# Row maxima turned in 32x32 blocks on VectorE, the first key tile's sums moved behind the third score, undivided value groups in the steps without maxima

**Profiler page.** The page is one execution under the profiler, slowest core; times in us unless marked ns, Lnnn a source line. Parts: engine busy times, 40 slices in busy tenths (PEclk is TensorE's granted clock), DMA queues, the critical chain, the costliest instruction groups (busy, mean ns, idle before and its releaser), DMA issues.

```text
span 354.7 us, 5892 instructions
## 1 busy us (share of the span) xinstructions
PE 338.1 (95%) x2076; PEld 170.1 (48%) x2077; DVE 218.3 (62%) x272; ACT 193.6 (55%) x362; POOL 107.2 (30%) x128
## 2 busy tenths in 40 slices
PE   6999998989999999999999989999999999999994
PEld 2564464443333333333333323336666666666783
DVE  6456599789999999999999960733612111121123
ACT  1474112467888888888888978891222222222200
POOL 7109954618752210606030050323500000000062
PEclk9999999999999999999999999999999999999999
DMA  7746517464370965000220004604111111101034
GB/s 225 249 146 164 106 58 228 126 148 83 91 212 17 423 273 181 4 2 2 72 109 3 3 0 190 272 2 148 36 38 48 41 54 36 59 30 44 15 106 146
DMA packets 18726, 37.14 MB, mean 105 GB/s; under 512 B 3301, under 2 KB 11109, under 8 KB 17541
## 3 DMA queue, kind: packets, MB, share of 16 engines
q1 hardware_dynamic: 14448, 30.03, 26.7%
q0 software_dynamic: 1264, 4.06, 3.8%
q10 hardware_dynamic: 2992, 2.75, 2.3%
HBM read 26.39 MB, written 10.22 MB: 103 GB/s over the span
## 4 chain that ended last, share of the span: by engine, by line
PE 55%; issue 24%; DVE 7%; POOL 5%; ACT 4%; DMA 3%; POOLq 0%; SPq 0%; DVEq 0%
PE ps L1150 21%; PE ps L1168 19%; PE ps L986 6%; DVE negmax L631 3%; ACT probs L522 2%; PE ps L1049 2%; POOL work L948 2%; POOL resid L941 1%; DMA work<-sorted_y,dest_i 1%; ACT resid L522 1%; PE ps L1243 1%; PE ps L1028 1%; PE ps L973 1%; DVE den L686 1%; DMA resid<-x 1%
## 5 line engine op out<-in xcount | busy, mean ns | idle before, releaser
L631 DVE TENSOR_REDUCE negmax<-ps 128x1 f32<-128x1024 f32 x128 | 153.6, 1222 | 21.0 <-PE ps L1049 20.6
L522 ACT ACTIVATE probs<-ps 128x512 f32<-128x512 f32 x172 | 92.9, 600 | 15.3 <-PE ps L1150 10.8
L1150 PE MATMUL ps<-stacks 50*128 50x512 f32 x256 | 93.5, 445 | 3.5 <-DVE negmax L631 1.3
L1049 PE MATMUL ps<-stacks 48*128 48x512 f32 x256 | 85.3, 445 | 0.0
L1150 PEld LDWEIGHTS ps<-stacks 50*128 50x128 f32 x256 | 38.5, 184 | 59.0 <-ACT probs L522 33.1
L1243 PE MATMUL ps<-arena,v_ones 128*128 x120 | 54.1, 593 | 0.0
L1168 PE MATMUL ps<-probs,v_ones 128*32 128x256 f32 (+1 forms) x640 | 53.2, 407 | 0.9 <-ACT work L534 0.7
L522 ACT ACTIVATE resid<-ps 128x512 f32<-128x512 f32 x84 | 45.8, 598 | 8.9 <-PE ps L1150 7.5
L747 DVE COPY v_ones<-ps 128x256 f32<-128x256 f32 x15 | 6.4, 425 | 66.7 <-PE ps L1219 66.7
L1049 PEld LDWEIGHTS ps<-stacks 48*128 48x128 f32 x256 | 35.5, 184 | 9.3 <-issue 4.5
L986 PE MATMUL ps<-work 128*128 128x512 f32 x64 | 33.5, 640 | 0.9 <-ACT probs L505 0.9
(11 more groups left out here) (137 smaller groups left out, 318.6 us busy)
## 6 DMA issues: line engine op xcount, KB each, us to landing
arena<-gate_up SPq DMA_DIRECT2D x8, 1024.0 KB, 7.0
arena<-down SPq DMA_DIRECT2D x8, 512.0 KB, 9.0
parts_k<-parts SPq DMA_DIRECT2D x8, 256.0 KB
parts_q<-parts SPq DMA_DIRECT2D x8, 256.0 KB
sorted_x<-den POOLq DMA_DIRECT2D x1, 1920.0 KB, 8.4
tile_x<-sorted_x SPq DMA_DIRECT2D x15, 128.0 KB, 2.0
sorted_y<-probs ACTq DMA_DIRECT2D x15, 128.0 KB, 1.7
stacks<-parts_k SPq DMA_DIRECT2D x6, 256.0 KB, 4.3
```

The costliest lines, as they stand in the source:

```text
L522: nc.scalar.activation(probs_of[step % 3][:, j, :], ps[:, ring_bank(e), :], ACT.Exp, scale=HD ** -0.5).then_inc(ring_read, 1)
L631: nc.vector.tensor_reduce(negmax[:, c, side, 4 * jj + qt:4 * jj + qt + 1], ps[:, 2 + 2 * (i % 2):4 + 2 * (i % 2), :], AX.XY, ALU.max, nega ...
L1049: last = pe.matmul(ps[:, 2 + 2 * (n % 2) + kh, :], q_stack[rows, g, c, jj, qt * P:(qt + 1) * P], k_stack[rows, g, jj, kh * HALF:(kh + 1) * ...
L1150: pe.matmul(ps[:, ring_bank(e), :], k_stack[rows, g, j % SLOTS, kt * P:(kt + 1) * P], q_stack[rows, g, c, j % SLOTS, :], start=True, stop= ...
```

**Old kernel.**

| what | before |
|---|---|
| median time (lowest to highest of 3) | 356.72 us (356.58 to 373.01) |
| profiled execution, its span | 356.55 us, 354.7 us |
| PE, DVE, ACT, POOL busy, share of the span | 95%, 62%, 55%, 30% |
| granted TensorE clock | 0.998 of full speed |
| a block of the score stage, 123.7 to 144.1 us: PE, DVE, ACT busy | 20.00, 19.33, 17.89 us |
| steps without maxima and the rest of that stage, 205.4 to 237.8 us: PE, ACT busy | 31.11, 27.95 us |
| the list of waits: first scores for the DMA of the maxima; wide ring for the last maximum | 0.7 us; 1.3 us |

**Reference program.**

```python
xn = layernorm(x)                                   # x: 1 x 1024 x 256
q = concat(q_half, rotary(q_half)); k = concat(k_half, rotary(k_half))
scores = einsum('bhqd,bhkd->bhqk', q, k) / sqrt(16)
attn = softmax(scores) @ v
shared = (silu(xn @ gate) * (xn @ up)) @ down
routed = one of 8 experts per token, scaled by a sigmoid of its logit
out = x + attn @ Wo.T + bo + shared + routed
```

**Change tried.** The maxima and their remainders now fill a tile of 128x32, which VectorE transposes in 32x32 blocks into another tile; TensorE's transpose, its place in the score ring and ScalarE's copy go. As a block transpose leaves the four query quarters on four bands of 32 partitions, SyncE loads each side with four DMAs instead of one. VectorE's turn stands behind three more maxima. The first key tile's value product (already undivided, all 512 queries) moves from behind the second score to behind the third, with its wait for the accumulator copy. In the steps without maxima, and in the two last ones, a value product of 512 queries takes the place of two of 256. The wide ring waits for all maxima but the last.

```diff
 def score_no(m, kt, j):
-    return GH * (NT * m + kt) + j + min(m, 2 * NG - 1) + (kt > 5 and m < 2 * NG - 1)
+    return GH * (NT * m + kt) + j
...
             def negmax_load(m, g, c):
-                if m == 0:
-                    sp.wait_ge(negmax_copied, 1)
-                else:
-                    sp.wait_ge(ring_read, turn_no(m) + 1)
+                sp.wait_ge(negmax_turned, m + 1)
                 for side in range(SIDES):
                     row = side * SIDE + KROWS
-                    sp.dma_start(q_words[row:row + 2, g, c, :, :],
-                                 negmax_rows[16 * side:16 * side + 16, :]).then_inc(negmax_in, 16)
+                    rows = q_words[row:row + 2, g, c, :, :].rearrange("a j (t b i) -> a (j t) b i", b=GH, i=STRIP)
+                    for b in range(GH):
+                        sp.dma_start(rows[:, :, b, :], negmax_turns[STRIP * b + 16 * side:STRIP * b + 16 * side + 16, :]).then_inc(negmax_in, 16)
...
-            def negmax_copy(m):
-                e = turn_no(m)
-                act.wait_ge(ring_full, e + 1)
-                act.wait_ge(negmax_in, 32 * m)
-                nc.scalar.copy(negmax_rows[:, :], ps[0:32, ring_bank(e), 0:P]).then_inc(ring_read, 1)
...
+            def negmax_turn(m):
+                dve.wait_ge(negmax_split, m + 1)
+                if not isinstance(m, int) or m > 0:
+                    dve.wait_ge(negmax_in, 16 * NEGMAX_LOADS * m)
+                nc.vector.transpose(negmax_turns[:, :], negmax_parts[:, :]).then_inc(negmax_turned, 1)
...
                 dve.wait_ge(negmax_split, m + 1)
-                maxima(m + 2, c, range(OVER))
+                maxima(m + 2, c, range(3))
+                negmax_turn(m + 1)
+                maxima(m + 2, c, range(3, OVER))
...
                 if e in (FIRST_WIDE, FIRST_WIDE + 1):
-                    pe.wait_ge(max_read, 2 * NG * 16)
+                    pe.wait_ge(max_read, 2 * NG * 16 - 1)
...
-            def negmax_turn_in_ring(m):
-                e = turn_no(m)
-                pe.wait_ge(negmax_split, m + 1)
-                pe.wait_ge(ring_read, ring_before(e))
-                pe.transpose(ps[:, ring_bank(e), 0:P], negmax_parts[:, :], ident).then_inc(ring_full, 1)
...
-                    for hf in range(2):
-                        score_tile(g, c, kt, 2 * hf)
-                        if paired:
-                            max_part(n + hf, 0)
-                        score_tile(g, c, kt, 2 * hf + 1)
-                        if paired:
-                            max_part(n + hf, 1)
-                        if kt == 2 and hf == 0 and 1 <= m < 2 * NG - 1:
-                            pe.wait_ge(acc_read, m)
-                        if before >= 0:
-                            weigh(before // NT, before % NT, hf)
-                        else:
-                            sgu_product(28 + 2 * step + hf)
-                    if kt == 5 and m + 1 < 2 * NG:
-                        negmax_turn_in_ring(m + 1)
+                    was_m, was_kt = (step - 2) // NT, (step - 2) % NT
+                    score_tile(g, c, kt, 0)
+                    if step < WIDE:
+                        max_part(n, 0)
+                    score_tile(g, c, kt, 1)
+                    if step < WIDE:
+                        max_part(n, 1)
+                    if step < 2:
+                        sgu_product(28 + 2 * step)
+                    elif step >= WIDE and was_kt > 0:
+                        weigh(was_m, was_kt, ALL)
+                    elif was_kt > 0:
+                        weigh(was_m, was_kt, LEFT, False)
+                    score_tile(g, c, kt, 2)
+                    if step < WIDE:
+                        max_part(n + 1, 0)
+                    if step >= 2 and was_kt == 0:
+                        if was_m == 0:
+                            pe.wait_ge(gu_read, 2 * NT)
+                        elif was_m < 2 * NG - 1:
+                            pe.wait_ge(acc_read, was_m)
+                        weigh(was_m, 0, ALL)
+                    score_tile(g, c, kt, 3)
+                    if step < WIDE:
+                        max_part(n + 1, 1)
+                    if step < 2:
+                        sgu_product(29 + 2 * step)
+                    elif step < WIDE and was_kt > 0:
+                        weigh(was_m, was_kt, RIGHT)
```

More of the change, by code:

```diff
@@ L65 @@
 STACK_LOADS = (8, 4)
+NEGMAX_LOADS = SIDES * GH
 WARM_UP = 16
@@ L79, in score_no @@
 def score_no(m, kt, j):
-    return GH * (NT * m + kt) + j + min(m, 2 * NG - 1) + (kt > 5 and m < 2 * NG - 1)
-def turn_no(m):
-    return score_no(m - 1, 5, GH - 1) + 1
+    return GH * (NT * m + kt) + j
 FIRST_WIDE = score_no(WIDE // NT, WIDE % NT, 0)
@@ L144, in build_kernel @@
         negmax = sb("negmax", [P, 2, SIDES, 8])
-        negmax_parts = sb("negmax_parts", [P, P])
-        negmax_rows = sb("negmax_rows", [2 * GH * 4, P])
+        negmax_parts = sb("negmax_parts", [P, STRIP])
+        negmax_turns = sb("negmax_turns", [P, STRIP])
         tile_exp_i = sb("tile_exp_i", [P, TILES], I32)
@@ L159, in build_kernel @@
         q_words, k_words = q_stack.bitcast(F32), k_stack.bitcast(F32)
-        cut = negmax_parts[:, 0:2 * GH * 4].rearrange("p (s a n) -> p s a n", s=SIDES, a=2)
-        cut_r = negmax_parts[:, 0:2 * GH * 4].bitcast(F32R).rearrange("p (s a n) -> p s a n", s=SIDES, a=2)
+        cut = negmax_parts[:, :].rearrange("p (s a n) -> p s a n", s=SIDES, a=2)
+        cut_r = negmax_parts[:, :].bitcast(F32R).rearrange("p (s a n) -> p s a n", s=SIDES, a=2)
         exp_w = words(0, E * WEXP).rearrange("p (e n) -> p e n", e=E)
@@ L266, in build_kernel @@
         split_step, negmax_split, negmax_turned = sem("split_step"), sem("negmax_split"), sem("negmax_turned")
-        negmax_copied, negmax_in = sem("negmax_copied"), sem("negmax_in")
+        negmax_in = sem("negmax_in")
         ring_full, ring_read, probs_used = sem("ring_full"), sem("ring_read"), sem("probs_used")
@@ L492, in _ @@
             high(1)
-            act.wait_ge(negmax_turned, 1)
-            nc.scalar.copy(negmax_rows[:, :], ps[0:32, 6, 0:P]).then_inc(negmax_copied, 1)
             shared_unit(5)
@@ L543, in _ @@
                         acc_copy(m - 1)
-                    if kt == 5 and m < 2 * NG - 1:
-                        negmax_copy(m + 1)
             def evacuate(i):
@@ L577, in _ @@
         def _(dve):
-            nc.vector.memset(negmax_parts[:, :], 0.0).then_inc(casts_ready, 1)
             nc.vector.memset(place[:, :, :, :].bitcast(F32), 0.0).then_inc(place_set, 1)
@@ L638, in negmax_cut @@
                 dve.wait_ge(max_read, 16 * (m + 1))
-                if m > 0:
-                    dve.wait_ge(negmax_turned, m)
                 nc.vector.tensor_copy(cut_r[:, :, 0, :], src).then_inc(split_step, 1)
@@ L670, in _ @@
             negmax_cut(0, 0)
+            negmax_turn(0)
             route(nc.vector.tensor_tensor(onehot, pick2, pickmax.unsqueeze(2).to_broadcast([P, NT, E]), ALU.is_equal))
@@ L717, in _ @@
             negmax_cut(1, 1)
+            negmax_turn(1)
             maxima(2, 0, range(OVER))
@@ L723, in _ @@
             maxima(2 * NG - 1, 1, range(OVER, 16))
+            negmax_turn(2 * NG - 1)
             def acc_copy(m):
@@ L921, in negmax_cut @@
                 pool.wait_ge(max_read, 16 * (m + 1))
-                pool.wait_ge(ring_full, turn_no(m - 1) + 1)
+                pool.wait_ge(negmax_turned, m)
                 nc.gpsimd.tensor_copy(cut_r[:, :, 0, :], src).then_inc(split_step, 1)
@@ L1052, in max_part @@
                     last.then_inc(max_scores, 1)
-            def negmax_turn(m, bank):
-                pe.wait_ge(negmax_split, m + 1)
-                pe.transpose(ps[:, bank, 0:P], negmax_parts[:, :], ident).then_inc(negmax_turned, 1)
             def max_pair(n):
@@ L1117, in _ @@
             pe.wait_ge(onehot_ready, 1)
-            pe.wait_ge(casts_ready, 2)
+            pe.wait_ge(casts_ready, 1)
             pe.wait_ge(ones_ready, 2)
@@ L1126, in _ @@
             pe.wait_ge(v_ready, 16)
-            negmax_turn(0, 6)
             sgu_product(22)
@@ L1140, in _ @@
             pe.wait_ge(ranks_ready, 1)
-            pe.wait_ge(negmax_copied, 1)
             def score_tile(g, c, kt, j):
@@ L1151, in score_tile, with weigh @@
                           q_stack[rows, g, c, j % SLOTS, :], start=True, stop=True).then_inc(ring_full, 1)
-            def negmax_turn_in_ring(m):
-                e = turn_no(m)
-                pe.wait_ge(negmax_split, m + 1)
-                pe.wait_ge(ring_read, ring_before(e))
-                pe.transpose(ps[:, ring_bank(e), 0:P], negmax_parts[:, :], ident).then_inc(ring_full, 1)
[L1159 to L1163, removed]
+            def weigh(m, kt, tt, done=True):
+                g = m // 2
                 pe.wait_ge(ring_read, score_no(m, kt, GH - 1) + 1)
-                if m == 0 and kt == 0:
-                    pe.wait_ge(gu_read, 16)
                 for j in range(GH):
```

(32 more changed lines are left out.)

**Forecast.** The prediction took TensorE to set the score stage's pace, a step every 2.46 us. From 356.7 us it took 6.4 of gains and added 3.5 for the first load and 1.0 for later loads: 354.8 us, range 351.8 to 358.6.

**Effect.** Run time went up by 0.62%.

The changed kernel took 359.62 us (median; 357.26 to 361.11), 1.0062 times the kernel before (95% interval 1.0036 to 1.0089): about 2.2 us slower, where 1.9 us less had been forecast and the range ended at 358.6 us. Eight of the eighteen executions of the kernel before took 369 us or more and are left out of the ratio as slow ones; none of the changed kernel's eighteen did. Six of the changed kernel's lie inside the forecast range; the profiled one is among them, at 357.79 us.

The account below looks back on a forecast made before the run.

Parts of the forecast that it names:

- the landing of its load: First block: eight issues instead of two land its load about 3.7 us later, less 0.25: a loss of about 3.5 us.
- VectorE's turn fits in its idle time: Score stage: VectorE, busy 19.3 of a block's 20.35 us, takes on the turn of the maxima at no added time.
- a cheaper undivided product: Steps without maxima: 1.00 us against twice 0.57, 0.14 us in each of 14 steps, perhaps 1.7 us gained.
- the earlier start of the ring of banks that hold the scores: Wide ring, used in the steps without maxima: starting it earlier gives some 0.6 us.
- ScalarE to need 2.26 of a step's 2.46 us: Steps without maxima: ScalarE's need of 2.26 of 2.46 us was the reason given for a gain of perhaps 1.7 us.
- The new place of each block's first value product: First key tile's sum, one behind the third score: recovers about 0.4 us in each of six blocks, 2.4 us.
- the transpose's 0.25 us: Each block: removing TensorE's transpose, which delays the next score by 0.25 us, seven times, gains 1.75 us in all.
- The later loads: Blocks after the first: loads end at 19.2 to 20.2 us, just where a 19.7 us block wants them; 1 us allowed for all.

**Why the prediction was wrong.**

**The main cause of the outcome is the first block's way to its maxima,** which costs more than the rest of the change brings. With that block alone put back to TensorE's transpose, ScalarE's copy and two DMAs, the kernel took 350.66 us against the changed kernel's 359.62, 9.0 us less. In the profiled executions the span falls from 356.0 to 347.7 us; 1.8 us of that are a stretch of low clock at 8 to 16 us, ahead of the changed work, and 6.5 us are the first block's way. The span of the kernel before was 354.7 us, so without this loss the change gains 7.0 us.

**The failed step: the first block was priced by the landing of its load alone.** The forecast added TensorE's longer wait as a mere delay, with nothing for the clock behind it, and put VectorE's turn at nothing. The load itself was seen: 3.5 us later, by eight issues of 0.6 us instead of two; from the first issue to landing it measured 6.5 instead of 3.7 us, 2.8 more. But TensorE stood still for 3.45 us and then had the lower clock, 0.89 and 0.68 of full speed in the eight microseconds from 76 us on, where the kernel before had 1.00: two shared-expert products took 2.02 us (2.09 with their overlap) instead of 1.18 (1.25). With the eight DMAs issued before the stores, so that TensorE did not wait for them, the kernel took 352.07 us, and 3.9 us of the span were gone besides those at 8 to 16 us. That 3.9 lies near the forecast's 3.5 is luck in part: 2.8 us of it are the load's, and about 1 us is left for the clock.

**"VectorE's turn fits in its idle time" failed for the first block.** That turn takes 0.21 us, but it stood ahead of the one-hot comparison (VectorE's marks of each token's expert, for which TensorE waits), which had just slipped in where one GpSimd operation gave way to the next. Pushed out of that gap, the comparison took 1.10 instead of 0.21 us; TensorE waited 2.7 instead of 1.7 us for the one-hot and fell to the lower clock, 0.76 and 0.82 from 60 to 68 us. With the turn alone moved behind the one-hot the comparison took 0.21 us again, the clock stayed full there, and the kernel took 355.59 us; 2.7 us of the span are this part. The Trainium skill, in "SBUF — State Buffer", section "Who interferes with whom", says that "A DVE instruction with two SBUF inputs contends with a GpSimd instruction that reads SBUF", and, of the pair of ports that the two engines share, that whichever issues first has it for its whole instruction while the other is blocked. The trace agrees, with 0.21 and 1.10 us for the same comparison of two tiles, and with a turn of one input that took 0.21 us beside a running GpSimd operation.

**The steps without maxima were mis-sized, by a missing mechanism.** The forecast took 1.7 us there from a cheaper undivided product and 0.6 us from the earlier start of the ring of banks that hold the scores. The stretch got 6.2 us shorter (36.08 to 29.91 us, the latter in the execution with the first tile's product in its old place). Division costs nothing: two halves side by side took 1.00 us, as the undivided product did, and the kernel with them 358.32 us. The gain is that one product in place of two stretches brings the last two scores of a step next to the first two of the next one. The kernel before showed it once: behind its one undivided product there (224.89 us, 1.00 us) four scores took 0.66 us, as long as two elsewhere. The two pairs use opposite halves of the array's rows, four scores take 0.69 us (214.35 to 215.04 us of the chain) where two took 0.66 (216.85 to 217.51 before the change), and TensorE no longer sets the pace: a step falls from 2.46 to 2.04 us, and ScalarE, at 14.24 of 16 us before, is busy 15.79 of 16. The forecast had held ScalarE to need 2.26 of a step's 2.46 us, which left little to gain; its 28 operations in 14.24 us are 0.51 us each on average, 2.03 us for a step's four. The windows of 219 to 235 us show it, of the kernel before:

```profile
219.00:235.00 16.00, 16.00 (x132) 5.79 (x124) 9.36 (x10) 14.24 (x28) 4.90 (x4) 1.00 0.54 221
```

and of the changed kernel, 32 instructions of ScalarE instead of 28:

```profile
219.00:235.00 16.00, 15.86 (x96) 5.14 (x96) 8.33 (x8) 15.79 (x32) 5.08 (x4) 1.00 0.65 255
```

The Trainium skill, in "TensorE: Matmul & The Clock Gate", section "Part 3: Packing small matmuls — row/col tiling", has matmuls on different row groups overlap; the trace agrees, by those 0.69 us. The undivided products alone, in the kernel before, made the same 2.03 us step and 353.32 us. The way into the stretch gives some 3 us more (32.93 against 29.91 us), of which about 1 us is a low clock in the one execution and some 2 us are left for the ring, which no longer waits 1.3 us for the last maximum and holds no transpose. How these 2 us divide was not tried.

**The new place of each block's first value product, behind the third score instead of the second, was worth nothing,** where 2.4 us had been forecast. TensorE no longer waits there for the copy of the accumulators (1.1 us in six waits with the product in its old place), but the time is spent again behind it. A block went from 20.35 to 20.11 us, which is the transpose's 0.25 us and no more; with the product back behind the second score it took 20.08 us. In the new place the next value product comes 0.4 us late instead (112.75 to 114.35 us, 1.60 where 1.23 is the rule). That ScalarE still has to fit in that copy is a likely reason, and not shown.

**The later loads cost nothing,** where 1 us had been allowed: the changed kernel waits for a load of maxima once, in the first block.

**The sum, put right for the profiled executions.** To the forecast of 354.8 us come 2.7 for the turn, 0.4 for the load and its clock (3.9 instead of 3.5) and 2.4 for the place that gave nothing; off it go 1.0 for the later loads and 3.9 for the steps without maxima (6.2 instead of 2.3). That is 355.4 us, and 357.2 with the 1.8 at 8 to 16 us; 357.79 was measured. That the miss was no larger is luck: the 3.9 us that were not foreseen in the steps without maxima hid most of what the turn and the place cost.

**What stays open.** Eleven of the changed kernel's eighteen runs have a granted clock of 0.964 to 0.970 and take 359.5 to 361.1 us, the profiled one 0.985 and 357.79. One execution of a near relative (first tile's product moved back, 359.49 us, clock 0.969) had the lower clock from 80 to 92 us, behind the load's wait; from landing to the second block's first product it took 36.7 us, where the kernel before, with that product in the same place, took 31.1. That the typical run of the changed kernel loses its last 2 us in the same way is a guess: no trace of such a run was taken, and single runs at clocks of 0.971 and 0.972 came also with the DMAs issued early (357.70 us) and with the first block put back (355.56 us), neither of which waits long for the load in its trace. The lower clock at 8 to 16 us comes and goes with TensorE's first wait, for the normalized tokens behind thirteen warm-up matmuls: that wait was 3.23 us in the changed kernel's trace (clock 0.86 and 0.72) and 2.85 with the two halves side by side (0.92 and 0.65), but 1.69 to 2.60 in the six other traces, where the clock stayed at 1.00. The wait is longer where the warm-up ends sooner (those matmuls took 3.71 us in the changed kernel's trace and up to 5.01 in others); why they do is not known. A kernel with the turn behind the one-hot and the early DMAs together was not run.

**What to carry to other kernels.**

A wait of TensorE is to be priced with the clock that follows it, and work put in front of a chain that TensorE waits for is to be checked against what the other engines do in just those microseconds, not against the engine's idle share. Before dividing or joining matmuls, see which neighbours that gives them: here two scores on one half of the array were nearly free beside two on the other (0.69 us for four, 0.66 for two), and the order decided whether they met. When one form of a step suits all blocks but the first, which has no earlier work to hide behind, let the first keep its own way, or start its load early (350.66 and 352.07 us here).

**What the runs showed that was not expected.**

- A VectorE operation of 0.21 us placed ahead of another delayed the other by 0.9 us more than its own length, by moving it out of a gap between two operations of GpSimd.
- Behind TensorE's waits of 2.7 to 3.45 us the clock was at its lower level in every trace; behind those of 1.5 to 2.6 us it was not. Behind a wait of 1.3 us for the last maximum it fell in one execution (0.50 from 208 to 211 us, with the undivided products alone) and not in the kernel before. The lower clock lasted for parts of 8 us in one execution and for 12 us and more in another.
- Two value products of 256 columns side by side take as long as one of 512 (1.00 us); apart, with scores between, they took 0.57 us each.
